# Second-hop slots of a two-layer relational aggregation bucketed by pairs of source tiles and halves of the relations, with 224 key columns in place of 448

## Chip, cores, metric

One core of a Trainium2 chip runs the whole program in one launch. The metric is the device time of that launch in microseconds; less is better. The kernel before takes 2360.25 us, the median of three runs (2357.38 to 2360.59).

## The reference, cut to what matters

A graph of 6250 nodes with 128 features and 106250 edges, sorted by destination, goes through three GCN layers, a log-softmax and a layer norm, then through two relational layers (four relations, a weight for each edge) and a last layer norm. The part that the change touches is the relational layer:

```python
def _rgcn_conv(x, src, dst, edge_type, edge_weight, W, root, bias):
    xj = x[src]
    m = jnp.zeros((xj.shape[0], W.shape[2]), dtype=x.dtype)
    for r in range(W.shape[0]):
        mask = (edge_type == r).astype(x.dtype)[:, None]
        m = m + mask * (xj @ W[r])
    m = m * edge_weight[:, None]
    out = jax.ops.segment_sum(m, dst, num_segments=x.shape[0])
    return out + x @ root + bias
h = jax.nn.relu(_rgcn_conv(x, src, dst, edge_type, ew, W1, root1, b1))
h = _rgcn_conv(h, src, dst, edge_type, ew, W2, root2, b2)
```

## The kernel before, in words

The program runs in order: degrees and edge keys; three GCN layers over dense adjacency blocks (layer 0 builds the 14 blocks, layers 1 and 2 read them back); a softmax and a norm; then two relational hops, `d` = 0 and 1, each a loop over 64 **parts**. A part is 13 tiles of 128 edges (1664 edges, sorted by destination, so that they reach at most WIN = 112 destination nodes). Work in the hops is ordered by semaphores alone: each engine runs its own list of instructions, and nothing is scheduled at run time.

**A part in a hop.** An edge of a part sits either in a slot or among the gathered rows. Slots: 36 buckets of 32 slots, bucket g holding edges whose source lies in tile g of 128 nodes; four buckets fill one slot tile, so there are BT = 9 slot tiles. Whatever doesn't fit (more than 32 in a bucket, or a source past tile 35) goes to OT = 5 tiles of rows gathered from DRAM. For each part:

- SP loads the part's list (which node of its tile each slot wants, broadcast to all partitions) and its records (`load_part`).
- VectorE (`part_step`) makes the one-hot `picks` from the list (`make_picks`), adds the window of three parts earlier (`add_window`), makes one one-hot row of KEYS = 4 x 112 = 448 columns (relation and destination) for each slot tile (`make_keys`), the low halves of the picked rows (`keep_low`) and the weighted one-hots of the gathered tiles (`make_hots`).
- TensorE runs three functions in this order: `pick` of part n, `key_sums` of part n-1, `close_window` of part n-2. `pick` multiplies the one-hots with the float16 high and low half of the node features (`x_parts`), 32 slots at a time into a quarter of the partitions, into PSUM banks `pa` 0, `pa` 1 and `pw` 0 (four slot tiles to a bank). `key_sums` sums the picked rows by key into `pc`. `close_window` multiplies the gathered rows with their one-hots, and the key sums with the four relation weights, into `pb`.
- ScalarE (`keep_picks`) scales each picked tile by its edge weights out of PSUM into the float32 tile `weighed` in SBUF (`weigh`) and copies that to float16 (`keep_high`); VectorE's `keep_low` subtracts the two. `pick` of the next part may write a bank as soon as `weigh` has read it (semaphore `weighed`).
- POOL gathers the rows of the OT tiles by indirect DMA.

The loop bodies hold four parts; `Step` carries the offsets. Half of the slot buffers are used by even parts, half by odd ones (`at.s`).

**Where the slots are made.** The edges are sorted into slots beside the GCN layers 1 and 2, on the engines' free time there. At the head of layer 1 VectorE runs `prepare_parts` (some twenty operations over all 832 edge tiles, each followed by a wait for itself, `then`), which writes the bucket number of every edge into `grp16`. Then, for each dense block of layer 1, `build_beside` runs five parts of `find_buckets` (a one-hot over buckets x 13 tiles, and a running sum `so_far`) and `keep_ranks` (three operations over the same width), before `scale_block` closes the block. TensorE takes one small product for each part (`rank_in_part`, L2024) between the seven pieces of its dense block (`dense_block`, L2047); it waits there for `so_far`. In layer 2 `move_edges` and `sum_slots` fill the slot tiles, ST = BT + OT = 14 of them.

Of the kernel before, what the change touches and what calls it, by code (L numbers as in the profile page):

```python
# [33 lines left out]
P = 128  # L34
N_NODES = 6250
N_EDGES = 106250
F = 128
R = 4
# [3 lines left out]
NODE_TILES = -(-N_NODES // P)  # L42
# [24 lines left out]

PT = 13
PARTS = TILES // PT
WIN = 112  # L70
BUCKETS = 36
CAP = 32
BT = BUCKETS * CAP // P
OT = 5
# [4 lines left out]
KEYS = R * WIN  # L79
LATE = PARTS - EARLY  # L80
# [121 lines left out]
def build(nc, x, src, dst, slots, first_dst, edge_type, weight, gcn_w, gcn_b, rel_w1, rel_w2,  # L202
# [9 lines left out]
    with ctx:  # L212
# [83 lines left out]
        own_p = sb("own_p", [P, 1])  # L296
# [72 lines left out]
        keys_hot = dis[:, 0:BT * KEYS].bitcast(F16).rearrange("p (s t n) -> p s t n", s=2, t=BT)  # L369
        at = BT * KEYS  # L370
# [3 lines left out]
        at += 2 * KEYS  # L374
        assert at <= NODES
        g16_all = g16[:, :, :, :].rearrange("p a t f -> p (a t f)")
        x_parts = g16_all[:, 0:2 * BUCKETS * F].rearrange("p (a t f) -> p a t f", a=2, t=BUCKETS)
        at = 2 * BUCKETS * F
# [3 lines left out]
        picks_kept = hT[:, at:at + 2 * BT * F].bitcast(F16).rearrange("p (s a t f) -> p s a t f", s=2, a=2, t=BT)  # L382
        at = ACC + 2 * NODES + 2 * BT * P
        recs = big[:, at:at + DEPTH * REC].rearrange("p (q n) -> p q n", q=DEPTH)
        assert at + DEPTH * REC <= NODE_TILES * GB
        spare = big[:, ACC + 2 * NODES:at].bitcast(F16)
        picks = spare[:, 0:2 * BT * P].rearrange("p (s n) -> p s n", s=2)
# [47 lines left out]

        X_CHUNKS = -(-BUCKETS // CT)

# [328 lines left out]
        def _(act):  # L766
# [205 lines left out]
            def bank_of_picks(u):  # L972
                return pa[:, u, :] if u < 2 else pw[:, 0, :]

            def weigh(d, at, u):

                act.wait_ge(hops.picked, at.count(BANKS, BANKS * (PARTS * d + 2) + u + 1))
                act.wait_ge(hops.low_made, at.count(BANKS, BANKS * PARTS * d + u + 1))
                for t in BANKED[u]:
                    a = activation(weighed[:, t, :], bank_of_picks(u)[:, (t % 4) * P:(t % 4 + 1) * P], ACT.Copy,  # L980
                                   scale=recs[:, at.q, 3 * ST + t:3 * ST + t + 1])
                a.then_inc(hops.weighed, 1)

            def keep_high(d, at, u):
                tiles = slice(BANKED[u][0], BANKED[u][-1] + 1)
                act.wait_ge(hops.weighed, at.count(BANKS, BANKS * (PARTS * d + 1) + u + 1))
                activation(picks_kept[:, at.s, 0, tiles, :], weighed[:, tiles, :], ACT.Copy).then_inc(hops.high_made, 1)
# [81 lines left out]
        def _(v):  # L1069
# [26 lines left out]
            then(v.tensor_scalar(own_p[:, :], w4_i[:, 0:1], 1.0 / DW, None, ALU.mult))  # L1096
# [110 lines left out]
            def make_picks(d, at):  # L1207
# [3 lines left out]
                v.tensor_scalar(picks[:, at.s, :], lists[:, at.s, :], own_p[:, 0:1], None, ALU.is_equal)\  # L1211
                 .then_inc(hops.picks_made, 1)
# [1020 lines left out]
```

## Time and profile before

| what | value |
| --- | --- |
| median of 3 runs | 2360.25 us |
| profiled execution, own time | 2357.04 us |
| its span | 2355.2 us |
| TensorE busy | 2111.9 us (90%) |
| VectorE busy | 1962.3 us (83%) |
| ScalarE busy | 1061.8 us (45%) |
| GpSimd busy | 753.8 us (32%) |
| mean granted TensorE clock | 0.952 of full speed |

The profiled execution is one run, 3.2 us below the median; the span is the part of it between the first and last instruction. Busy shares are averages over stages. In the timeline rows below stand the start and the duration in us, the engine (PE is TensorE, DVE VectorE, ACT ScalarE, POOL GpSimd), the line, the operation, output and inputs, the shape, how many instructions one row merges, and in brackets the idle time ahead of it with what ended it; a row's duration holds the last instruction's whole latency, so the time that work takes up is read from start to start. Rows by stage give the window, its length, then busy us and instructions of PE, PE's weight loads, DVE, ACT and POOL, the granted clock, the DMA share and GB/s. Rows by line end with the busy us in all and the mean ns of one. In the span GCN layer 1 lies from about 587 to 890 us, layer 2 up to about 1245 us, the first hop from about 1365 to 1815 us and the second from about 1870 to 2310 us.

### The profile page before, as it was taken

The page shows a single profiled execution, that of the slowest core. Times are in us where ns is not written, and L with a number is a line of the kernel's source. Part 1 is how long each engine was busy: PE and PEld are TensorE (multiplying, and loading weights), DVE is VectorE, ACT ScalarE, POOL GpSimd, SP SyncE. Part 2 cuts the span into 40 slices and gives each one's busy share as a digit, 9 for nine tenths or more (in the row PEclk, how much of TensorE's full clock was granted, in tenths as well). Part 3 has the DMA queues.
Part 4 walks back from the last instruction along what each step waited for, and adds up shares of the span by engine and source line. Part 5 has one row for each costly group of instructions (what it writes and reads, how often), then busy time and mean ns, then how long its engine had stood idle before and what let it go on. Part 6 is the DMA issues. An engine that isn't in the chain of part 4 may idle for free.

```text
span 2355.2 us, 65574 instructions
## 1 busy us (share of the span) xinstructions
PE 2111.9 (90%) x21504; PEld 1376.0 (58%) x21504; DVE 1962.3 (83%) x5366; ACT 1061.8 (45%) x2463; POOL 753.8 (32%) x757
## 2 busy tenths in 40 slices
PE   7589999998999996899994899999999799999992
PEld 6456666666444444455452367777774377777772
DVE  7699999995898896878788588888884488888885
ACT  0177777773000001000013656666665466666664
POOL 1101111110000000000002077777772277777770
PEclk9769999999999998999996999999999899999995
DMA  3024444446888883678732543333444433343331
GB/s 103 21 97 192 191 191 191 191 179 262 299 272 264 266 269 127 210 240 252 239 116 80 203 102 99 100 99 98 98 98 146 140 90 99 99 100 100 98 84 55
DMA packets 124399, 362.60 MB, mean 154 GB/s; under 512 B 46290, under 2 KB 54204, under 8 KB 122524
## 3 DMA queue, kind: packets, MB, share of 16 engines
q1 hardware_dynamic: 93340, 315.68, 39.3%
q0 software_dynamic: 21104, 43.69, 8.1%
q10 hardware_dynamic: 9872, 2.15, 0.5%
q8 instruction: 48, 0.79, 0.1%
q14 instruction: 35, 0.29, 0.0%
HBM read 251.73 MB, written 109.71 MB: 153 GB/s over the span
## 4 chain that ended last, share of the span: by engine, by line
PE 51%; DVE 27%; issue 17%; DVEq 2%; ACT 2%; POOL 0%; DMA 0%; ACTq 0%; POOLq 0%
PE pc L1830 19%; DVE kept L1420 8%; PE pb L1840 6%; PE pa L1817 5%; PE pb L1845 5%; PE pa L2047 4%; PE pw L1915 2%; DVE kept L1487 2%; PE pb L1915 2%; DVE kept L1415 2%; PE pa L1987 2%; DVE kept L1545 2%; DVE kept L1499 1%; DVE kept L1551 1%; DVEq L1420 1%
## 5 line engine op out<-in xcount | busy, mean ns | idle before, releaser
L708 POOL DMA_INDIRECT kept<-rel_table,big x640 | 652.9, 1020 | 361.1 <-issue 191.7
L2047 PE MATMUL pa<-big,g 128*128 128x448 f16 x2744 | 543.2, 355 | 4.8 <-issue 4.8
L1830 PE MATMUL pc<-dis,hT 128*128 128x448 f16 x2304 | 463.0, 356 | 3.9 <-DVE hT L1226 3.9
L2047 PEld LDWEIGHTS pa<-big,g 128*128 128x128 f16 x2744 | 263.4, 99 | 238.6 <-issue 11.9
L779 ACT ACTIVATE g<-pa,big 128x128 f32<-128x128 f32 x1024 | 278.2, 382 | 275.8 <-PE pa L1817 261.5
L1830 PEld LDWEIGHTS pc<-dis,hT 128*128 128x128 f16 x2304 | 216.4, 98 | 207.9 <-issue 6.1
L1219 DVE TENSOR_SCALAR dis<-iota,big 128x448 f16<-128x448 f16 x1152 | 327.5, 347 | 0.3 <-PE pc L1830 0.3
L1420 DVE TENSOR_SCALAR kept<-iota,kept 128x196 f16<-128x196 f16 x1568 | 317.6, 274 | 0.0
L1987 PE MATMUL pa<-big,g 128*128 128x448 f16 x1372 | 315.8, 353 | 0.8 <-POOL big L731 0.8
L1226 DVE TENSOR_TENSOR hT<-g,hT 128x512 f16<-128x512 f32 (+1 forms) x384 | 201.3, 550 | 107.6 <-ACT hT L779 107.5
L779 ACT ACTIVATE big<-pw 128x784 f32 (+2 forms) x245 | 190.6, 778 | 88.0 <-PE pw L2004 40.3
L779 ACT ACTIVATE big<-pb 128x784 f32 (+2 forms) x245 | 190.4, 777 | 60.9 <-PE pb L2004 46.9
L779 ACT ACTIVATE hT<-hT,bg (+1 forms) x42 | 28.0, 666 | 392.5 <-DVE hT L1410 392.5
L779 ACT ACTIVATE hT<-g 128x512 f16<-128x512 f32 (+1 forms) x384 | 199.6, 575 | 0.0
L1840 PEld LDWEIGHTS pb<-dis,kept 128*128 128x128 f32 x1280 | 162.8, 192 | 12.0 <-issue 0.5
L1233 DVE TENSOR_SCALAR dis<-iota,big 128x112 f32<-128x112 f32 x640 | 168.8, 352 | 0.0
L1987 PEld LDWEIGHTS pa<-big,g 128*128 128x128 f16 x1372 | 130.0, 97 | 65.8 <-POOL big L731 1.2
L1840 PE MATMUL pb<-dis,kept 128*128 128x112 f32 x1280 | 161.8, 273 | 0.0
L719 POOL TENSOR_TENSOR hT<-hT,dis (+1 forms) x28 | 41.7, 1488 | 361.1 <-ACT hT L779 361.1
L731 POOL TENSOR_TENSOR big<-big,ident 128x128 f16 (+3 forms) x56 | 26.4, 500 | 385.7 <-ACT big L779 385.7
L1817 PE MATMUL pa<-g,big 128*32 128x128 f16 x8192 | 140.0, 221 | 5.7 <-DVE big L1211 2.0
L2004 PE MATMUL pw<-kept 128*128 128x196 f16 x784 | 115.6, 268 | 26.3 <-DVE kept L1420 24.6
(288 smaller groups left out, 2611.4 us busy)
## 6 DMA issues: line engine op xcount, KB each, us to landing
big<-a_dram SPq DMA_DIRECT2D x196, 784.0 KB, 4.3
a_dram<-big SPq DMA_DIRECT2D x14, 5488.0 KB, 15.2
big<-list_dram SPq DMA_DIRECT2D x128, 288.0 KB
rel_table<-big SPq DMA_DIRECT2D x98, 256.0 KB, 2.0
kept<-rel_table,big POOLq DMA_INDIRECT x640
big<-rec_dram SPq DMA_DIRECT2D x128, 30.5 KB
out<-big SPq DMA_DIRECT2D x6, 448.0 KB
rec_dram<-kept ACTq DMA_DIRECT2D x64, 30.5 KB, 2.9
```

Of the source, the lines that this page charges most:

```text
L708: pool.indirect_dma_start(out=part_rows[:, at.q * OT + t, :], out_offset=None, in_=rel_tables[d], in_offset=bass.IndirectOffsetOnAxis(ap=r ...
L779: return act.activation(out_, in_, func, **kw)
L1219: hot = v.tensor_scalar(keys_hot[:, at.s, t, :], iota16[:, :], recs[:, at.q, ST + t:ST + t + 1], None, ALU.is_equal)
L1226: v.tensor_tensor(picks_kept[:, at.s, 1, tiles, :], weighed[:, tiles, :], picks_kept[:, at.s, 0, tiles, :], ALU.subtract).then_inc(hops.lo ...
L1233: hot = v.tensor_scalar(whots[:, at.s, t, :], iota[:, 0:WIN], recs[:, at.q, 2 * ST + n:2 * ST + n + 1], recs[:, at.q, 3 * ST + n:3 * ST + ...
L1420: hot = v.tensor_scalar(key_hot[t][:, r * 2 + h, :], iota16[:, 0:DKEYS], key_t[:, bass.ds(w0 * 2 + (r * 2 + h), 1)], None, ALU.is_equal)
L1817: mm = pe.matmul(bank[a * CAP:(a + 1) * CAP, (t % 4) * P:(t % 4 + 1) * P], picks[:, at.s, g * CAP:(g + 1) * CAP], x_parts[:, half, g, :], ...
L1830: mm = pe.matmul(pc[:, at.s, 0:KEYS], picks_kept[:, at.s, half, t, :], keys_hot[:, at.s, t, :], start=(t == 0 and half == 0), stop=(t == B ...
L1840: mm = pe.matmul(pb[:, at.s, 0:WIN], part_rows[:, at.q * OT + t, :], whots[:, at.s, t, :], start=(t == 0), stop=False)
L1845: mm = pe.matmul(pb[:, at.s, 0:WIN], wr[:, d, r, :], sums[:, at.s, r * WIN:(r + 1) * WIN], start=False, stop=(r == R - 1))
L1987: mm = pe.matmul(pa[:, s, 0:GB], g16[:, part, hi, :], a_blocks[:, s, hi, :], start=(part == 0 and hi == 0), stop=(part == 1 and hi == NODE ...
L2047: mm = pe.matmul(pa[:, s, 0:GB], g16[:, half, h, :], a_blocks[:, s, h, :], start=(h == 0 and half == 0), stop=(h == NODE_TILES - 1 and hal ...
```

## The change

Buckets are made of pairs of source tiles and halves of the four relations: 20 pairs (256 nodes each, 40 source tiles) x 2 halves = 40 buckets of 32 slots, BT = 10 slot tiles. The first 20 buckets hold relations 0 and 1, the last 20 relations 2 and 3, so the keys of one slot tile need only 224 columns. A slot may now want one of 256 nodes: there are two one-hots for it (`own_p` and `own_p` + 128), and `pick` sums four products in place of two. The gathered tiles go from 5 to 4 (ST stays 14). `weigh` scales the picked tile in place in PSUM, and `keep_high` and `keep_low` read it there; so `pick` of the next part waits for `low_made`. The bucket number takes five operations in `prepare_parts` where it took one. On the inputs of this run all edges fit: no part has more than 633 edges outside the slots before (of 640) or 502 after (of 512).

```diff
-BUCKETS = 36
+BUCKETS = 40
+PAIRS = BUCKETS // 2
...
-OT = 5
+OT = 4
...
+HALF_KEYS = KEYS // 2
...
-        weighed = g16_all[:, at:at + 2 * BT * F].bitcast(F32).rearrange("p (t f) -> p t f", f=F)
...
+        def bank_of_picks(u):
+            return pa[:, u, :] if u < 2 else pw[:, 0, :]
+
+        def weighed_tiles(u):
+            return bank_of_picks(u)[:, 0:len(BANKED[u]) * F].rearrange("p (t f) -> p t f", f=F)
...
                 act.wait_ge(hops.picked, at.count(BANKS, BANKS * (PARTS * d + 2) + u + 1))
-                act.wait_ge(hops.low_made, at.count(BANKS, BANKS * PARTS * d + u + 1))
                 for t in BANKED[u]:
-                    a = activation(weighed[:, t, :], bank_of_picks(u)[:, (t % 4) * P:(t % 4 + 1) * P], ACT.Copy,
-                                   scale=recs[:, at.q, 3 * ST + t:3 * ST + t + 1])
+                    picked = bank_of_picks(u)[:, (t % 4) * P:(t % 4 + 1) * P]
+                    a = activation(picked, picked, ACT.Copy, scale=recs[:, at.q, 3 * ST + t:3 * ST + t + 1])
...
-                activation(picks_kept[:, at.s, 0, tiles, :], weighed[:, tiles, :], ACT.Copy).then_inc(hops.high_made, 1)
+                activation(picks_kept[:, at.s, 0, tiles, :], weighed_tiles(u), ACT.Copy).then_inc(hops.high_made, 1)
...
-                v.tensor_scalar(picks[:, at.s, :], lists[:, at.s, :], own_p[:, 0:1], None, ALU.is_equal)\
-                 .then_inc(hops.picks_made, 1)
+                for which in range(2):
+                    pick = v.tensor_scalar(picks[at.s][:, which, :], lists[:, at.s, :], own_p[:, which:which + 1], None,
+                                           ALU.is_equal)
+                pick.then_inc(hops.picks_made, 1)
...
-                    hot = v.tensor_scalar(keys_hot[:, at.s, t, :], iota16[:, :], recs[:, at.q, ST + t:ST + t + 1],
+                    hot = v.tensor_scalar(keys_hot[:, at.s, t, :], iota16[:, 0:HALF_KEYS], recs[:, at.q, ST + t:ST + t + 1],
...
-                then(v.tensor_scalar(slot_i, rel_i[:, :], 9, None, ALU.logical_shift_right))
+
+
+                half16 = vals[:, :, 5]
+                then(v.tensor_scalar(slot_i, rel_i[:, :], 1, 1, ALU.logical_shift_right, ALU.bitwise_and))
+                then(v.tensor_copy(half16, slot_i))
+                then(v.tensor_scalar(slot_i, rel_i[:, :], 10, None, ALU.logical_shift_right))
+                then(v.scalar_tensor_tensor(half16, slot_i, float(PAIRS), half16, op0=ALU.is_ge, op1=ALU.max))
+                then(v.scalar_tensor_tensor(slot_f, half16, float(PAIRS), slot_i, op0=ALU.mult, op1=ALU.add))
...
-                    pe.wait_ge(hops.weighed, at.count(BANKS, BANKS * PARTS * d + u + 1))
-                    bank = pa[:, u, :] if u < 2 else pw[:, 0, :]
+                    pe.wait_ge(hops.low_made, at.count(BANKS, BANKS * PARTS * d + u + 1))
+                    bank = bank_of_picks(u)
                     for t in BANKED[u]:
-                        for half in range(2):
+                        for n in range(4):
+                            which, half = divmod(n, 2)
...
+                    of_half, n = divmod(t, BT // 2)
                     for half in range(2):
-                        mm = pe.matmul(pc[:, at.s, 0:KEYS], picks_kept[:, at.s, half, t, :], keys_hot[:, at.s, t, :],
-                                       start=(t == 0 and half == 0), stop=(t == BT - 1 and half == 1))
+                        mm = pe.matmul(pc[:, at.s, of_half * HALF_KEYS:(of_half + 1) * HALF_KEYS],
+                                       picks_kept[:, at.s, half, t, :], keys_hot[:, at.s, t, :],
+                                       start=(n == 0 and half == 0), stop=(n == BT // 2 - 1 and half == 1))
```

On TensorE, in the second of the four parts of a loop body (`pa` and `pw` hold the picks, `pc` the key sums, `pb` the window), the program before reads, with the semaphores that a row waits for:

```order
L1817 MATMUL pa<-g,big 32x128 [waits part_weighed]
L1817 MATMUL pa<-g,big 32x128 x31
L1811 REGISTER_ALU
L1817 MATMUL pa<-g,big 32x128 [waits part_weighed]
L1817 MATMUL pa<-g,big 32x128 x31
L1811 REGISTER_ALU
L1817 MATMUL pw<-g,big 32x128 [waits part_weighed]
L1817 MATMUL pw<-g,big 32x128 x7
L1828 REGISTER_ALU [waits part_sums_kept,part_low_made]
L1830 MATMUL pc<-dis,hT 128x448 [waits part_keys_made]
L1830 MATMUL pc<-dis,hT 128x448 x7
```

and the same place of the change:

```order
L1833 MATMUL pa<-g,big 32x128 [waits part_low_made]
L1833 MATMUL pa<-g,big 32x128 x63
L1826 REGISTER_ALU
L1833 MATMUL pa<-g,big 32x128 [waits part_low_made]
L1833 MATMUL pa<-g,big 32x128 x63
L1826 REGISTER_ALU
L1833 MATMUL pw<-g,big 32x128 [waits part_low_made]
L1833 MATMUL pw<-g,big 32x128 x31
L1845 REGISTER_ALU [waits part_sums_kept,part_low_made]
L1848 MATMUL pc<-dis,hT 128x224 [waits part_keys_made]
L1848 MATMUL pc<-dis,hT 128x224 x9
```

The picks grow from 72 to 160 instructions, each bank's first one waits for VectorE's low half in place of ScalarE's weighing, and the key sums go from 18 of 448 columns to 20 of 224.

On VectorE, in the same part (`hT` holds the high and low halves, `own_p` the node numbers; the list stands in `big`), the change reads:

```order
L1218 TENSOR_SCALAR dis<-big,own_p 128x1280 x2
L1247 REGISTER_ALU
L1249 ISA
L1249 TENSOR_TENSOR big<-big,pb 128x112
L1227 TENSOR_SCALAR dis<-iota,kept 128x224 x5
L1233 REGISTER_ALU
L1234 TENSOR_TENSOR hT<-pa,hT 128x512
L1227 TENSOR_SCALAR dis<-iota,kept 128x224 x5
L1233 REGISTER_ALU
L1234 TENSOR_TENSOR hT<-pa,hT 128x512
L1234 TENSOR_TENSOR hT<-pw,hT 128x256
L1241 TENSOR_SCALAR dis<-iota,kept 128x112 x4
```

The order of steps is that of before: there the first row was one instruction of 1152 columns, the key rows 4 and then 5 of 448 columns, the last low half 128 columns from SBUF, and the last row 5.

On VectorE in `prepare_parts`, between the subtraction of the parts' first nodes and the test for the window, the change reads:

```order
L1464 TENSOR_TENSOR kept<-dst_f,kept 128x832
L1471 TENSOR_SCALAR kept<-rel_i 128x832
L1472 CAST kept<-kept 128x832
L1473 TENSOR_SCALAR kept<-rel_i 128x832
L1474 SCALAR_TENSOR_TENSOR kept<-kept 128x832
L1475 SCALAR_TENSOR_TENSOR kept<-kept 128x832
L1476 TENSOR_SCALAR kept<-kept 128x832
```

Before, one row (L1460, a TENSOR_SCALAR from `rel_i`) stood where the five rows L1471 to L1475 now stand.

## Rows read from the trace of the kernel before

**Rows 1.** Busy time by stage: layer 1, then the first hop.

```profile
650.00:692.00 42.00, 38.27 (x207) 19.29 (x206) 37.90 (x53) 1.33 (x2) 3.21 (x2) 1.00 0.84 268
1500.00:1800.00 300.00, 300.00 (x4712) 217.37 (x4700) 254.44 (x834) 189.86 (x568) 216.77 (x213) 1.00 0.39 98
```

**Rows 2.** Timeline of TensorE over one part of the first hop.

```profile
1625.59 1.08 PE L1817 MATMUL pa<-g,big 128*32 128x128 f16 x64
1626.49 0.28 PE L1817 MATMUL pw<-g,big 128*32 128x128 f16 x8
1626.71 3.58 PE L1830 MATMUL pc<-dis,hT 128*128 128x448 f16 x18
1630.12 1.26 PE L1840 MATMUL pb<-dis,kept 128*128 128x112 f32 x10
1631.22 1.06 PE L1845 MATMUL pb<-dis,wr 128*128 128x112 f32 x8
1632.21 0.29 PE L1817 MATMUL pa<-g,big 128*32 128x128 f16 x8
```

**Rows 3.** Timeline of TensorE in layer 0: 196 columns, back to back.

```profile
301.54 0.51 PE L2004 MATMUL pw<-kept 128*128 128x196 f16 x4
301.88 0.50 PE L2004 MATMUL pb<-kept 128*128 128x196 f16 x4
```

**Rows 4.** Timeline of VectorE over the same part of the first hop.

```profile
1625.39 1.32 DVE L1233 TENSOR_SCALAR dis<-iota,big 128x112 f32<-128x112 f32 x5
1626.64 0.50 DVE L1211 TENSOR_SCALAR big<-big,own_p 128x1152 f16<-128x1152 f16 x1
...
1627.25 1.06 DVE L1219 TENSOR_SCALAR dis<-iota,big 128x448 f16<-128x448 f16 x4
1629.16 0.69 DVE L1226 TENSOR_TENSOR hT<-g,hT 128x512 f16<-128x512 f32 x1 [0.85 <-ACT hT L779]
1629.77 1.51 DVE L1219 TENSOR_SCALAR dis<-iota,big 128x448 f16<-128x448 f16 x5
1631.20 0.88 DVE L1226 TENSOR_TENSOR hT<-g,hT 128x512 f16<-128x512 f32 x2
```

**Rows 5.** Timeline of ScalarE over the same part.

```profile
1626.44 2.17 ACT L779 ACTIVATE g<-pa,big 128x128 f32<-128x128 f32 x8 [2.02 <-PE pa L1817]
1628.45 0.68 ACT L779 ACTIVATE hT<-g 128x512 f16<-128x512 f32 x1
```

**Rows 6.** Groups by line of VectorE, 587 to 1000 us.

```profile
L1492 DVE TENSOR_TENSOR_SCAN kept<-kept 128x468 f16<-128x468 f16 x64 | 72.4, 1132 | 2.2
L1506 DVE TENSOR_REDUCE kept<-kept 128x468 f16 (+1 forms) x64 | 64.1, 1001 | 7.6
L1487 DVE TENSOR_TENSOR kept<-iota,kept 128x468 f16<-128x468 f16 x64 | 41.5, 649 | 0.0
...
L1545 DVE TENSOR_TENSOR kept<-iota,kept 128x1664 f16<-128x1664 f16 x12 | 22.7, 1888 | 0.2
...
L1533 DVE TENSOR_TENSOR kept<-kept 128x832 f16<-128x832 f16 x2 | 5.9, 2930 | 0.1
...
L1531 DVE TENSOR_TENSOR kept<-kept 128x832 f32<-128x832 int32 x2 | 2.6, 1276 | 0.1
...
L1515 DVE TENSOR_TENSOR_SCAN kept<-kept 128x832 f16<-128x832 f16 x1 | 1.9, 1891 | 0.0
...
L1468 DVE CAST kept<-kept 128x832 f16<-128x832 int32 x1 | 1.6, 1567 | 0.0
...
L1530 DVE TENSOR_SCALAR kept<-rel_i 128x832 int32<-128x832 int32 x2 | 1.2, 594 | 0.2 <-DVE tiny L1525 0.2
```

**Rows 7.** Timeline of VectorE in layer 1: ends of two blocks.

```profile
649.55 0.68 DVE L1410 SCALAR_TENSOR_TENSOR hT<-pa,tiny,dis 128x448 f32 x1 [0.99 <-PE pa L2047]
670.61 0.68 DVE L1410 SCALAR_TENSOR_TENSOR hT<-pa,tiny,dis 128x448 f32 x1 [1.00 <-PE pa L2047]
```

**Rows 8.** Timeline of TensorE at layer 1's first small product.

```profile
612.90 0.23 PE L2024 MATMUL pc<-kept,before 128*128 128x36 f16 x1 [0.39 <-DVE kept L1492]
```

More of the change, by code:

```diff
@@ L374, in build @@
         at += 2 * KEYS
+        picks = [dis[:, at:at + BT * P].bitcast(F16).rearrange("p (a n) -> p a n", a=2)]
+        at += BT * P
         assert at <= NODES
@@ L377, in build @@
         x_parts = g16_all[:, 0:2 * BUCKETS * F].rearrange("p (a t f) -> p a t f", a=2, t=BUCKETS)
[L378 to L379 removed]
         at = (CHUNKS - 3) * CN
         picks_kept = hT[:, at:at + 2 * BT * F].bitcast(F16).rearrange("p (s a t f) -> p s a t f", s=2, a=2, t=BT)
+        recs = kept[:, DEPTH * OT * F:DEPTH * OT * F + DEPTH * REC].rearrange("p (q n) -> p q n", q=DEPTH)
         at = ACC + 2 * NODES + 2 * BT * P
[L384 to L385 removed]
+        assert at <= NODE_TILES * GB
         spare = big[:, ACC + 2 * NODES:at].bitcast(F16)
[L387 removed]
+        picks.append(spare[:, 0:2 * BT * P].rearrange("p (a n) -> p a n", a=2))
         lists = spare[:, 2 * BT * P:4 * BT * P].rearrange("p (s n) -> p s n", s=2)
@@ L1095, in _ @@
             then(v.tensor_copy(iota16[:, :], iota[:, 0:KEYS]))
-            then(v.tensor_scalar(own_p[:, :], w4_i[:, 0:1], 1.0 / DW, None, ALU.mult))
+            then(v.tensor_scalar(own_p[:, 0:1], w4_i[:, 0:1], 1.0 / DW, None, ALU.mult))
+            then(v.tensor_scalar(own_p[:, 1:2], own_p[:, 0:1], float(P), None, ALU.add))
             def make_hist_iota():
@@ L1225, in keep_low @@
                 v.wait_ge(hops.high_made, at.count(BANKS, BANKS * PARTS * d + u + 1))
-                v.tensor_tensor(picks_kept[:, at.s, 1, tiles, :], weighed[:, tiles, :], picks_kept[:, at.s, 0, tiles, :],
+                v.tensor_tensor(picks_kept[:, at.s, 1, tiles, :], weighed_tiles(u), picks_kept[:, at.s, 0, tiles, :],
                                 ALU.subtract).then_inc(hops.low_made, 1)
@@ L1465, in prepare_parts @@
                                             op0=ALU.is_lt, op1=ALU.add))
-                then(v.scalar_tensor_tensor(grp16, temp, float(NONE + 1), slot_i, op0=ALU.mult, op1=ALU.add))
-                then(v.tensor_scalar(slot_i, rel_i[:, :], 2, P - 1, ALU.logical_shift_right, ALU.bitwise_and))
+                then(v.scalar_tensor_tensor(grp16, temp, float(NONE + 1), slot_f, op0=ALU.mult, op1=ALU.add))
+                then(v.tensor_scalar(slot_i, rel_i[:, :], 2, 2 * P - 1, ALU.logical_shift_right, ALU.bitwise_and))
                 then(v.tensor_copy(vals[:, :, 3], slot_i))
-                then(v.tensor_scalar(slot_i, rel_i[:, :], R - 1, None, ALU.bitwise_and))
+                then(v.tensor_scalar(slot_i, rel_i[:, :], R // 2 - 1, None, ALU.bitwise_and))
                 then(v.scalar_tensor_tensor(vals[:, :, 4], slot_i, float(WIN), off_f, op0=ALU.mult, op1=ALU.add))
@@ L1513, in place_edges @@
                 then(v.scalar_tensor_tensor(over16, rank16, 0.0, over16, op0=ALU.is_equal, op1=ALU.add))
-                then(v.scalar_tensor_tensor(over16, grp16, float(NODE_TILES), over16, op0=ALU.is_lt, op1=ALU.mult))
+                then(v.scalar_tensor_tensor(over16, grp16, float(NONE), over16, op0=ALU.is_lt, op1=ALU.mult))
                 v.tensor_tensor_scan(over_so_far, mask16, over16, 0.0, ALU.mult, ALU.add).then_inc(over_ready, 1)
@@ L1817, in pick @@
                                 mm = pe.matmul(bank[a * CAP:(a + 1) * CAP, (t % 4) * P:(t % 4 + 1) * P],
-                                               picks[:, at.s, g * CAP:(g + 1) * CAP], x_parts[:, half, g, :],
-                                               start=(half == 0), stop=(half == 1))
+                                               picks[at.s][:, which, g * CAP:(g + 1) * CAP],
+                                               x_parts[:, half, g % PAIRS * 2 + which, :],
+                                               start=(n == 0), stop=(n == 3))
                     mm.then_inc(hops.picked, 1)
```

8 lines of the change are left out of this document (3 added, 5 removed).

## The prediction

> **What bounds the kernel now.** I read the stages first, then the timeline of one part on each engine, then the waits and the timeline of layer 1. Stage by stage, TensorE is busy for all of a window in the hop, at the full granted clock (1.00), while VectorE has idle time left (254 of 300 us) [rows 1]. The timeline of one part says why: pick (1625.59 to 1626.71, 1.12 us), key sums (to 1630.12, 3.41 us), gathered tiles (to 1631.22, 1.10 us), relation weights (to 1632.21, 0.99 us), then at once the next pick [rows 2]. That is 6.62 us a part with no gap, so in the hops TensorE's own work is the bound, 128 parts of it.
>
> In GCN layer 1, where the slots are prepared, it is otherwise. Two closes of a block lie 21.06 us apart, and each waits 1.0 us for TensorE [rows 7]; but TensorE is busy for only 38.27 of 42 us there [rows 1], because it waits in turn for the running sums of VectorE. The ring is: close a block, five finds and scans with four rank steps between them on VectorE, then TensorE's last piece of the block, then the next close. VectorE's work is on it except for the last rank step. At the head of the layer TensorE is already waiting (0.39 us) for the first scan [rows 8], which follows `prepare_parts` on VectorE, so that is on the path too.
>
> **The hops on TensorE.** Picks: 64 products take 0.90 us from start to start, 14.06 ns each, and the 72 take 1.12 us, so about 0.11 us goes for the change-over to the key sums [rows 2]. 160 at the same spacing make 2.25 + 0.11 = 2.36 us, +1.24. Key sums: 18 of 448 columns in 3.41 us are 189.4 ns each [rows 2]; four of 196 columns, each with weights of its own, start 0.34 us apart from the next four, 85 ns each [rows 3]. So weight loads don't hold products of this size up, and the line through both gives 96.6 ns at 224 columns: 20 make 1.93 us, -1.48. Gathered tiles: ten instructions in 1.10 us, eight after, 0.88 us, -0.22. Relation weights stay. Sum: 2.36 + 1.93 + 0.88 + 0.99 = 6.16 us a part, 0.46 less, and over 128 parts **-59 us**. The bounds on this alone are a line through the origin for the key sums (448 columns halved, 94.7 ns, 6.12 us a part) and the unit cost of the gathered tiles (110 ns, 6.43 us), which is nearer a product in float32 than this one; I take 96.6, since 196 columns is the nearest row.
>
> **What must stay under 6.16 us.** VectorE has in a part now: the pick one-hot and the window 0.61 us, nine key rows 1.06 and 1.43, three low halves 0.61 and 0.81 (1631.20 to the next 1632.01, one part after 1625.39), five gathered one-hots 1.25: 5.8 us, and 0.85 us of idle time before the first low half [rows 4]. After: a second pick one-hot (another 0.43, and 0.04 on each for 128 columns more), 1.12 with the window; ten key rows of half the width. Their price lies between half (0.14) and all (0.28) of one now; the 1152 columns of the pick in 0.50 against about 0.28 for 448 put the slope at 0.31 ns a column and the price at 0.21, 2.1 in all; low halves 1.42 x 1280/1152 = 1.57; four gathered one-hots 1.0. That sums to 5.8 us again, 5.1 to 6.5 with the bounds. So it hides behind TensorE, by 0.36 us only.
>
> The new wait: a bank is free for the next pick only when its low half is made. Followed from a pick's start: 0.90 us for two banks' products; 0.40 from the last product to ScalarE (32 end at 1626.04, the weighing starts at 1626.44); eight weighings in 2.01; 0.71 to the first low half [rows 2, 4, 5]; then 0.61, 1.05 for five key rows and 0.61 for the second low half. That is 6.29 us, and the next part needs that bank at 6.16 + 0.90 = 7.06. The wait is covered by 0.7 us. Its first bank is due at 6.16 and free at about 4.6; the third is later still. Weighing into PSUM instead of SBUF, and reading it back from there, no row shows; below, it is free or a gain that goes unused (ScalarE is not the bound); above, it eats that 0.7 us, and past it half of the excess lands on each part, since the ring closes over two. I take the present prices. Key sums wait for the low halves as they do now, right behind the pick. POOL's gathers get shorter. Lists grow by a ninth; their loads are issued as before, well over a period ahead.
>
> **The slots in layer 1.** 36 to 40 buckets make each of the five operations 52 columns longer. Scan: 1891 ns at 832 and 1132 at 468 columns, 2.09 ns each, +108 ns. Find: 1888 at 1664 and 649 at 468, 1.04 ns, +54 ns. Reduce: 54 by that slope, 111 by proportion to its 1001 ns; I take 100, as it costs far more than its width [rows 6]. The add is as wide, +54 by the find's slope; the multiply 0 to 54, I take 27. A block of five parts has five finds and scans and four of the rest on the ring: 5 x 162 + 4 x 181 = 1.53 us (1.24 to 1.69). Twelve such blocks, one of four parts and the last rank step: **+20 us** (16 to 22). The cover that TensorE's last piece gives to the fifth rank step stays (1.0 us idle against +0.18).
>
> `prepare_parts` gets four operations more: a shift like the row of 594 ns, a copy into every sixth float16 like the one of 1567, a two-input one with such an output like the one of 2930, and one that reads it like the one of 1276 [rows 6]; each also waits for itself. **+6.5 us** (6 to 9: TensorE stands idle some 7 us there, and may restart at the lower clock). Nothing hides it, since TensorE waits already.
>
> **The rest.** Four more tiles of node features to split before each hop, and a first round of the loop that has to pass the new wait: +3 us (1 to 6). Own time 2357.0 - 59 + 20 + 6.5 + 3 = 2327.5; the median of the runs stands 3.2 us above the profiled execution, so I put it at **2329 us**.
>
> **Rivals.**
> - *TensorE can't be fed at 14 ns for 160 products in a row.* The row shows 72 with their weight loads [rows 2], after 1.0 us of only eight slow instructions in which a queue can fill; nothing shows more. Place: the pick. It decides from 2.59 us a pick (the hops' gain is then 0.23 x 128 = 29.5 us, all of the costs), that is 16.7 ns for each of the 88 beyond 72. At 21 ns, half as much again, the pick takes 2.97 and the part 6.77 us: 2357 + 19 + 29.5 = 2406; at 28 ns 2484. For it: a part now has 108 products in 6.62 us, and would have 188 in less. Against it: the 64 are evenly spaced to the end.
>   The Trainium skill, page "Runtime: NRT & Kernel Launch", section "Instruction fetch mechanics", speaks of an issue floor of about 20 sequencer cycles for an instruction; with 1.2 GHz ("TensorE: Matmul & The Clock Gate", "Wait — 56ns, not 53.3ns?") that is by estimate 16.7 ns, 5.3 us for 160 products and their loads, a part of 9.1 us and some 350 us more in all. The trace does not agree for a burst: 144 instructions took 1.12 us, 7.8 ns each [rows 2].
> - *VectorE or the new wait becomes the bound.* Keys at 0.28 each, or low halves dearer out of PSUM, put VectorE at 6.3 to 6.5 us; a weighing of 0.40 us puts the wait at 6.4. At 6.45 us the hops give 22 us, less than the costs: 2365. For it: only 0.36 us of cover. Against it: a row of half the width at the same price is unlikely, and no wait but one lies in VectorE's part.
> - *The slot work in layer 1 is hidden after all*, so that only the hops count: 2301. Against it: the 1.0 us of idle time in a block is the ring's own and not slack [rows 7].
>
> **Chances.** Forecast (2312 to 2345, from 6.08 to 6.28 us a part and the bounds of layer 1): 0.57. Hidden slot work, about 2301: 0.07. VectorE or the wait, 2345 to 2380: 0.20. Feeding, 2385 to 2480: 0.16. The range 2300 to 2385 leaves out the feeding and the best of the hidden case. Within 0.2% (4.7 us, about what three runs of this kernel can tell from no change) I count the middle of the second rival: same 0.09; faster 0.69; slower 0.22.
>
> **What the changed profile would show.** Right: TensorE busy for all of a window in the hops, a part in about 6.16 us, 128 pick products of two banks in 1.8 us, 20 key sums in 1.93; an idle gap before VectorE's first low half; closes in layer 1 22.6 us apart; TensorE's first wait there near 7 us. Wrong: picks much longer than 2.4 us with TensorE evenly slow (feeding); gaps on TensorE ahead of a bank's first pick that VectorE ends (the wait); VectorE without any idle time in a part (VectorE); blocks still 21 us apart (hidden slots).

## The result, and the profile after

The changed kernel takes **2348.35 us** (median of 5 runs, 2342.36 to 2350.97), the kernel before on the same chip 2360.25 us: a ratio of 0.995 with a 95% interval of 0.9936 to 0.9965. It is faster, by 12 us where 31 were forecast. The execution that was profiled took 2348.54 us, 8.5 us less than the profiled one of before; its span is 2346.8 us, 8.4 us less.

Most of the forecast's steps can be read off the trace. Stages first (columns as in [rows 1]):

```profile
650.00:692.00 42.00, 36.31 (x195) 18.20 (x194) 38.32 (x49) 1.34 (x2) 3.54 (x2) 1.00 0.76 247
1500.00:1800.00 300.00, 298.25 (x9222) 284.13 (x9210) 267.79 (x949) 210.95 (x659) 181.93 (x185) 1.00 0.36 95
```

TensorE is still nearly always busy in the hop and VectorE has 32 us of 300 left. The 1.75 us that TensorE lacks here fall at the hop's end, outside the loop (rows further down); from 1500 to 1700 us, inside the loop, it counts as busy for 200.00 of 200 us. The busy time hardly shows short gaps, as each product counts as busy for some 0.2 us while the next starts 14 ns after it, so the loop has to be read row by row. Two parts of it, to set beside [rows 2]:

```profile
1694.54 1.97 PE L1833 MATMUL pa<-g,dis 128*32 128x128 f16 x128
1696.33 0.62 PE L1833 MATMUL pw<-g,dis 128*32 128x128 f16 x32
1696.88 2.09 PE L1848 MATMUL pc<-dis,hT 128*128 128x224 f16 x20
1698.81 1.06 PE L1859 MATMUL pb<-dis,kept 128*128 128x112 f32 x8
1699.71 1.06 PE L1864 MATMUL pb<-dis,wr 128*128 128x112 f32 x8
1700.69 2.17 PE L1833 MATMUL pa<-g,big 128*32 128x128 f16 x128
1702.65 0.66 PE L1833 MATMUL pw<-g,big 128*32 128x128 f16 x32
1703.24 2.09 PE L1848 MATMUL pc<-dis,hT 128*128 128x224 f16 x20
```

The first pick takes 2.34 us to the key sums, as forecast (2.36); the next, of the same size, 2.55. The weight loads of that second pick show what happens inside it:

```profile
1700.69 1.07 PEld L1833 LDWEIGHTS pa<-g,big 128*32 128x32 f16 x75
1701.91 0.78 PEld L1833 LDWEIGHTS pa<-g,big 128*32 128x32 f16 x53
```

After 75 loads none comes for 0.15 us (1701.76 to 1701.91), though VectorE had made the low half that the second bank waits for by 1700.65, before this pick began. After the gap the loads run at 14 ns again to the end. Read product by product, 36 of the 48 picks between 1450 and 1755 us have one such gap, 0.16 us on the mean, 35 of the 36 between the 66th and the 101st product. What runs short in it no row shows; the experiments narrow it down.

The trace of before has this gap too, in 3 of its 124 picks of 72, at the 69th to the 71st product, all in the second hop and with no packet of instructions near them. One such pick of before, 1.36 us to the key sums in place of 1.12:

```profile
1988.50 1.08 PE L1817 MATMUL pa<-g,big 128*32 128x128 f16 x64
1989.41 0.52 PE L1817 MATMUL pw<-g,big 128*32 128x128 f16 x8
1989.86 3.58 PE L1830 MATMUL pc<-dis,hT 128*128 128x448 f16 x18
```

Where TensorE's code stands in a straight line (the first parts of a hop, ahead of the loop, and the last, behind it) there are longer stalls. In the rows from the start of the first hop, `issue` in a bracket means that the profile shows nothing that the engine waited for:

```profile
1392.15 0.29 PE L1833 MATMUL pw<-g,dis 128*32 128x128 f16 x7
1394.16 0.56 PE L1833 MATMUL pw<-g,dis 128*32 128x128 f16 x25 [1.72 <-issue]
...
1398.68 0.57 PE L1833 MATMUL pa<-g,big 128*32 128x128 f16 x26 [0.38 <-issue]
```

And from its end:

```profile
1772.03 0.24 PE L1833 MATMUL pw<-g,dis 128*32 128x128 f16 x3
1772.86 0.62 PE L1833 MATMUL pw<-g,dis 128*32 128x128 f16 x29 [0.59 <-issue]
...
1783.38 1.86 PE L1833 MATMUL pa<-g,dis 128*32 128x128 f16 x120
1786.02 0.29 PE L1833 MATMUL pa<-g,dis 128*32 128x128 f16 x8 [0.79 <-issue]
```

The queue that brings instructions moved 64 packets of 16 KB in the whole run (queue, kind: packets, MB, share), 48 before:

```profile
q8 instruction: 64, 1.05, 0.2%
```

In 1450 to 1750 us, inside the loop, there is no such packet at all, so the short gaps there fall while nothing is brought in. The long stalls do go with these packets. Behind the first pick of each hop, the two hops have 13 stalls of 0.3 us or more with `issue` in the bracket on picks and key sums, 11.6 us in all, and each of the 13 ended 1.25 to 1.61 us after a packet had landed (the one of 1.72 us, for instance, ended at 1394.16, 1.49 us behind a landing at 1392.66). Four lie ahead of the loop, four behind it and five in the loop's first turn: code that runs for the first time, and not only straight code. The hops of the kernel before have no such stall.

The Trainium skill, page "Runtime: NRT & Kernel Launch", section "Instruction fetch mechanics", says that an engine's instructions are refilled in blocks of 16 KiB, that TensorE holds 128 KiB (2048 instructions), and that the cost of crossing a block is mostly hidden. The trace agrees on the block and, with four parts of about 400 instructions each that run without any fetch, is in line with the size. On the cost it differs here: the 13 stalls took 0.4 to 1.7 us each.

Layer 1 answers to [rows 7] and [rows 8] as forecast. Two closes, and TensorE's first small product, which waits for the first scan:

```profile
660.51 0.68 DVE L1418 SCALAR_TENSOR_TENSOR hT<-pa,tiny,dis 128x448 f32 x1 [0.82 <-PE pa L2066]
683.03 0.68 DVE L1418 SCALAR_TENSOR_TENSOR hT<-pa,tiny,dis 128x448 f32 x1 [0.82 <-PE pa L2066]
```

```profile
621.48 0.24 PE L2043 MATMUL pc<-kept,before 128*128 128x40 f16 x1 [7.06 <-DVE kept L1507]
```

Blocks are 22.52 us apart (21.06 before), and TensorE's wait at the head went from 0.39 to 7.06 us.

**Where the time went**, by the same marks in both traces: code ahead of layer 1 that the change doesn't touch +1.9 us (from run to run); `prepare_parts` +6.5 (the first close of layer 1 moves from 610.43 to 618.85, less the 1.9); from there to the last close of layer 2 +18.7; to the first pick +1.4 (now 1390.2, 28.5 later). Then the hops: the first gathered tile comes 16.8 us behind the first pick before and 18.2 now, and from the first to the last gathered tile it takes 418.1 us before and 399.1 now, in the second hop 17.0 and 19.9, and 412.9 and 392.9. The hops give 35 us in all, not 59. Between the hops and behind them -2.1. Together -8.4, the difference of the spans.

### The profile page after: what moved, and what is told of

Same layout as the page of the kernel before. It is cut to its first block, busy times and chain, and to the rows that moved or that the text cites. A ratio compares the mean times of both kernels' runs of the same rounds, so it can differ in the third digit from the quotient of the medians.

```text
span 2346.8 us, 88159 instructions
## 1 busy us (share of the span) xinstructions
PE 2072.9 (88%) x32772; PEld 1524.1 (65%) x32772; DVE 1978.5 (84%) x5499; ACT 1087.0 (46%) x2591; POOL 603.3 (26%) x629
## 4 chain that ended last, share of the span: by engine, by line
PE 50%; DVE 28%; issue 17%; ACT 2%; DVEq 2%; POOL 0%; ACTq 0%; DMA 0%; SPq 0%; POOLq 0%
PE pa L1833 11%; PE pc L1848 11%; DVE kept L1428 8%; PE pb L1864 5%; PE pb L1859 5%; PE pa L2066 4%; PE pw L1833 2%; PE pw L1934 2%; DVE kept L1502 2%; PE pb L1934 2%; DVE kept L1423 2%; PE pa L2006 2%; DVE kept L1560 2%; DVE kept L1514 1%; DVE kept L1566 1%
## 5 line engine op out<-in xcount | busy, mean ns | idle before, releaser
L717 POOL DMA_INDIRECT kept<-rel_table,kept x512 | 499.6, 976 | 477.8 <-DMA kept<-rec_dram 346.7
L788 ACT ACTIVATE pa<-pa,kept 128x128 f32<-128x128 f32 x1024 | 276.0, 355 | 263.3 <-PE pa L1833 261.5
L1848 PE MATMUL pc<-dis,hT 128*128 128x224 f16 x2560 | 268.0, 260 | 2.4 <-issue 2.0
L1227 DVE TENSOR_SCALAR dis<-iota,kept 128x224 f16<-128x224 f16 x1280 | 267.4, 289 | 0.0
L1234 DVE TENSOR_TENSOR hT<-pa,hT 128x512 f16<-128x512 f32 x256 | 175.7, 687 | 68.0 <-ACT hT L788 66.3
L788 ACT ACTIVATE hT<-pa 128x512 f16<-128x512 f32 x256 | 168.4, 658 | 0.0
L1241 DVE TENSOR_SCALAR dis<-iota,kept 128x112 f32<-128x112 f32 x512 | 143.5, 354 | 0.0
L1833 PE MATMUL pa<-g,dis 128*32 128x128 f16 x8192 | 133.8, 220 | 9.8 <-issue 6.9
L2023 PEld LDWEIGHTS pw<-kept 128*128 128x128 f16 x784 | 91.8, 150 | 68.5 <-DVE kept L1428 29.9
L1423 DVE TENSOR_TENSOR kept<-wr,kept 128x1024 f16<-128x1024 f16 x196 | 134.8, 688 | 1.4 <-PE pb L2023 1.4
```

Source lines behind the costliest of these rows:

```text
L717: pool.indirect_dma_start(out=part_rows[:, at.q * OT + t, :], out_offset=None, in_=rel_tables[d], in_offset=bass.IndirectOffsetOnAxis(ap=r ...
L788: return act.activation(out_, in_, func, **kw)
L1227: hot = v.tensor_scalar(keys_hot[:, at.s, t, :], iota16[:, 0:HALF_KEYS], recs[:, at.q, ST + t:ST + t + 1], None, ALU.is_equal)
L1234: v.tensor_tensor(picks_kept[:, at.s, 1, tiles, :], weighed_tiles(u), picks_kept[:, at.s, 0, tiles, :], ALU.subtract).then_inc(hops.low_ma ...
L1241: hot = v.tensor_scalar(whots[:, at.s, t, :], iota[:, 0:WIN], recs[:, at.q, 2 * ST + n:2 * ST + n + 1], recs[:, at.q, 3 * ST + n:3 * ST + ...
L1423: v.tensor_tensor(low_hot[:, t], low_iota, low_t[:, bass.ds(w0 * 2, 2 * QW)].unsqueeze(1).to_broadcast([P, P, 2 * QW]), ALU.is_equal)
```

## Experiments

Times beside a run's own number are those of the kernel before on the same chip. "A part" is the mean from one gathered tile to the next over 48 parts of the loop; the changed kernel has 6.29 us there.

**Bursts of 64.** The same instructions, the pick's banks between halves of the key sums:

```diff
+            def pick_and_key(d, at, before):
+                pick_bank(d, at, 0)
+                half_of_key_sums(d, before, 0)
+                pick_bank(d, at, 1)
+                half_of_key_sums(d, before, 1)
+                pick_bank(d, at, 2)
...
-                        pick(d, Step(c4, r + 2))
-                        key_sums(d, Step(c4, r + 1))
+                        pick_and_key(d, Step(c4, r + 2), Step(c4, r + 1))
```

> The same instructions on TensorE in another order: a bank's pick products (64, 64, 32) stand between halves of the key sums (10 products each) and the window's products, in place of 160 in a row. Theory (a queue of instructions runs dry inside a long burst, and fills again while slow products run): no gap in the picks, a part in the loop 6.16 to 6.20 us in place of 6.26, whole 2333 to 2339 us. Rival 1 (the supply of instructions is short on the mean, about 15.6 ns for each of 403 a part): a part stays at 6.26 us, 2345 to 2350. Rival 2 (the banks come later, so that ScalarE's and VectorE's work on them ends late): TensorE waits for VectorE, a part above 6.3, 2352 or more.

2416.29 us (before 2358.59, ratio 1.0242, 1.0225 to 1.026). A part takes 6.88 us, and no pick in the loop has a gap:

```profile
1692.88 1.08 PE L1833 MATMUL pa<-g,dis 128*32 128x128 f16 x64
1694.12 1.13 PE L1852 MATMUL pc<-dis,hT 128*128 128x224 f16 x10 [0.17 <-DVE hT L1234]
1695.18 1.08 PE L1833 MATMUL pa<-g,dis 128*32 128x128 f16 x64
1696.19 1.13 PE L1852 MATMUL pc<-dis,hT 128*128 128x224 f16 x10
1697.25 0.63 PE L1833 MATMUL pw<-g,dis 128*32 128x128 f16 x32
1697.81 1.15 PE L1875 MATMUL pb<-dis,kept 128*128 128x112 f32 x8
```

The gap goes, as the theory says, but the time is the second rival's (above 6.3 us, 2352 or more), and only a part of that has the rival's cause: each change of kind costs about 0.1 us, in either direction (64 products 1.01 us to the next row, where 64 x 14.06 ns are 0.90; ten key sums 1.06 where half of 1.93 is 0.97). With the added changes the rows sum to 6.67 us a part, 0.5 more than the parts of the changed kernel without a gap. On top of that the key sums now begin earlier in a part and wait for the low halves, as the second rival said, in the row with 0.17 us. The 0.5 us for changes was in none of the expectations.

**Sixteen empty instructions** in the slow stretch of each part:

```diff
                 mm.then_inc(hops.rows_used, 1)
+                for _ in range(16):
+                    pe.nop(nofuse=True)
```

> TensorE gets 16 empty instructions in each part behind the four gathered tiles, in the stretch where its products take 110 ns each. Theory (the supply is short only inside the burst of 160 products, and catches up in the slow stretches): the empty ones are covered, a part 6.25 to 6.30 us, whole 2345 to 2355. Rival (supply short on the mean, 15.6 ns for each instruction): 16 more cost 0.25 us a part, 32 us in all, about 2380, with more and longer gaps in the picks.

2348.03 us (one run), a part 6.30 us, and 44 gaps of 0.14 us on the mean between the same marks, where the changed kernel has 36 of 0.16. So the supply of instructions is not short on the mean: that would have cost 0.25 us a part. Together with the run before, the likely reading is that it is short inside a burst, after some 130 instructions or more (65 products and their weight loads), and catches up while slow products run. That is inferred from where the gaps come and go; no trace shows the supply itself.

**The loop takes four more parts**, so that two picks in place of six stand in straight code at a hop's end:

```diff
-                with pe.Fori(0, (LATE - 2) // DEPTH) as c4:
+                with pe.Fori(0, (LATE + 4 - 2) // DEPTH) as c4:
...
-                for i in range(LATE, PARTS + 2):
+                for i in range(LATE + 4, PARTS + 2):
```

> TensorE's loop takes four parts more, so that four fewer stand in straight code at the end of a hop. Theory (straight code is fetched in pieces of 16 KB that come late for a burst): the stalls of 0.8 and 1.0 us in the tail's picks at the end of the first hop go, in the second hop as much less; whole 2345 to 2347 us, 2 to 3 us below the changed kernel. Rival (stalls at the end come from waits for other engines): they stay, 2348.

2346.63 us (before 2358.59, ratio 0.9951, 0.9935 to 0.9968): not to be told from the changed kernel by its time. In the trace the two stalls are gone (the same stretch as the rows of the end above):

```profile
1768.61 2.01 PE L1833 MATMUL pa<-g,dis 128*32 128x128 f16 x128
1770.41 0.65 PE L1833 MATMUL pw<-g,dis 128*32 128x128 f16 x32
...
1781.14 2.15 PE L1833 MATMUL pa<-g,dis 128*32 128x128 f16 x128
1783.09 0.87 PE L1833 MATMUL pw<-g,dis 128*32 128x128 f16 x32
```

From the first pick of all to the last gathered tile it is 1.8 us less. At the end of the second hop it is otherwise: one stall of 1.17 us, in one of the two picks that are left in straight code, stands where the changed kernel has 0.48 and 0.49. So the stalls leave the code that the loop now runs again, and stay in what runs once; the run moved 52 packets in place of 64.

**The second bank's wait taken at the pick's start:**

```diff
+                pe.wait_ge(hops.low_made, at.count(BANKS, BANKS * PARTS * d + 2))
                 for u in range(BANKS):
-                    pe.wait_ge(hops.low_made, at.count(BANKS, BANKS * PARTS * d + u + 1))
+                    if u == 2:
+                        pe.wait_ge(hops.low_made, at.count(BANKS, BANKS * PARTS * d + u + 1))
```

> The wait for the second bank's low half is taken at the pick's start, together with the first bank's, so that none stands in the middle of the 128 products. Theory (feeding): the gap of 0.15 to 0.2 us near the 70th product stays, a part 6.26 us. Rival (the new wait in the stream makes the gap): the 128 products run through, 1.80 us each time, a part 6.16, whole about 2336.

2376.88 us (one run). Neither held on the time. About every fourth part now waits for VectorE ahead of the pick, and a part is 6.40 us:

```profile
1696.20 1.97 PE L1835 MATMUL pa<-g,big 128*32 128x128 f16 x128 [0.53 <-DVE hT L1234]
1697.99 0.62 PE L1835 MATMUL pw<-g,big 128*32 128x128 f16 x32
1698.55 1.71 PE L1850 MATMUL pc<-dis,hT 128*128 128x224 f16 x16
```

Between the same marks 15 of 48 picks still have a gap, in the 68th to the 104th product, with no wait in those 128; of the 12 picks behind a wait of TensorE, 11 have none (1.79 us for 128). So the wait in the stream doesn't make the gap, though this run has fewer gaps, and not only behind waits, which stays open; and the wait has no 0.9 us to spare. The rest of the loss lies in the straight code, where the stalls stand at other places and are longer, each again 1.3 to 1.6 us behind the landing of a packet (from this run's tail). Why they are longer, no run shows:

```profile
1770.25 0.41 PE L1835 MATMUL pw<-g,dis 128*32 128x128 f16 x16 [1.40 <-issue]
...
1784.90 0.78 PE L1835 MATMUL pw<-g,dis 128*32 128x128 f16 x27 [2.03 <-issue]
```

**The pick's two buffers changed places:**

```diff
-        picks.append(spare[:, 0:2 * BT * P].rearrange("p (a n) -> p a n", a=2))
+        picks.insert(0, spare[:, 0:2 * BT * P].rearrange("p (a n) -> p a n", a=2))
```

> The two buffers of the pick one-hots change places: even parts read big, odd parts dis. Theory (feeding): the gap goes by the place in the stream of instructions, not by the buffer: odd parts, now reading dis, are the long ones nearly always; total as the changed kernel. Rival (reads of big are slower, or collide with writes there): the parts that read big are the long ones, now the even ones.

2346.73 us (one run). In the changed kernel the odd parts, reading `big`, had a gap in 24 of 24 picks, the even ones in 12. Now the odd parts read `dis`, and they still have a gap in 24 of 24, the even ones in 17:

```profile
1673.13 2.15 PE L1833 MATMUL pa<-g,dis 128*32 128x128 f16 x128
...
1679.47 2.09 PE L1833 MATMUL pa<-g,big 128*32 128x128 f16 x128
...
1685.74 2.17 PE L1833 MATMUL pa<-g,dis 128*32 128x128 f16 x128
```

The gap goes by the place in the stream, not by the memory that is read. Why odd parts have it more often than even ones stays open.

**Only the high halves of the node features are picked** (80 products; the sums are less exact):

```diff
-                        for n in range(4):
+                        for n in (0, 2):
                             which, half = divmod(n, 2)
...
-                                               start=(n == 0), stop=(n == 3))
+                                               start=(n == 0), stop=(n == 2))
```

> The changed kernel with the low halves of the node features left out of the pick (80 products in place of 160, the sums are less exact). Theory (in the hops TensorE is the bound by a little only, VectorE with 5.8 us a part next): no gap in the picks, a part 5.75 to 5.95 us, VectorE without idle time, whole 2285 to 2310. Rival (the new wait for the low halves is what holds a part at 6.2): a part 6.1 to 6.3, 2335 to 2350. If neither is near, a part would be TensorE's own 5.0 us, about 2190.

2255.03 us (one run), a part 5.68 us: below the theory's 5.75 to 5.95 us, far from both others. TensorE stands idle in the hop, and what ends it is VectorE's low half (1500 to 1700 us; us in total, times, longest):

```profile
PE pa L1833 <- DVE hT L1234: 15.8, 35, 0.9
```

That could be the new wait or a VectorE that is late with all of its work. The same stretch of VectorE decides (columns as in [rows 1]):

```profile
1500.00:1700.00 200.00, 183.92 (x4100) 170.12 (x4103) 196.06 (x706) 157.41 (x493) 143.19 (x142) 1.00 0.44 109
```

```profile
DVE big L1218 <- issue: 3.5, 8, 0.5
DVE big L1218 <- PE pw L1833: 0.5, 1, 0.5
```

VectorE is busy for 196 of 200 us and never waits for ScalarE's copy there; nearly all of the rest is 0.44 us once in a turn of its loop, ahead of the first operation, where it reads the four parts' first nodes (`value_load`). So the theory had the mechanism right, VectorE is the next bound, and its price was too dear: 5.5 us a part and 0.1 for the loop, not 5.8. Below the 6.29 us of the changed kernel that leaves 0.6 us. The new wait isn't reached in this run, so its cover at 6.29 is 0.6 us or more.

**The kernel before with ranks over 40 buckets** (the loops, buffers and product of `find_buckets` and `keep_ranks`, 36 to 40; edges of the four extra buckets are sent on as before):

```diff
+RANKED = 40
...
-                                iota16[:, 0:BUCKETS].unsqueeze(2).to_broadcast([P, BUCKETS, PT]),
+                                iota16[:, 0:RANKED].unsqueeze(2).to_broadcast([P, RANKED, PT]),
...
+                then(v.scalar_tensor_tensor(over16, grp16, float(BUCKETS), over16, op0=ALU.is_ge, op1=ALU.max))
```

> The kernel before, with only its rank work in layer 1 done over 40 buckets in place of 36 (four buckets that stay unused, and one more operation at the head of layer 2 that puts their edges among the others). Theory (VectorE's work is all on the ring of layer 1): blocks 22.5 us apart in place of 21.06, and 17 to 22 us more in all, with 1 to 3 for the extra operation. Rival (rank work is hidden, and the changed kernel loses its time elsewhere): 0 to 4 us.

2377.47 us (before 2360.62, ratio 1.0073, 1.0058 to 1.0089), 17 us more, with the blocks of the changed kernel:

```profile
697.42 0.68 DVE L1411 SCALAR_TENSOR_TENSOR hT<-pa,tiny,dis 128x448 f32 x1 [0.82 <-PE pa L2049]
719.93 0.68 DVE L1411 SCALAR_TENSOR_TENSOR hT<-pa,tiny,dis 128x448 f32 x1 [0.83 <-PE pa L2049]
```

They are 22.51 us apart. The rank work costs what was forecast, and what the changed kernel lacks against the forecast is not there.

**A better version.** The slot number from four operations with contiguous outputs, and the longer loop:

```diff
-                half16 = vals[:, :, 5]
+                half, pair_i = in_kept(0, TILES), temp.bitcast(I32)
                 then(v.tensor_scalar(slot_i, rel_i[:, :], 1, 1, ALU.logical_shift_right, ALU.bitwise_and))
-                then(v.tensor_copy(half16, slot_i))
-                then(v.tensor_scalar(slot_i, rel_i[:, :], 10, None, ALU.logical_shift_right))
-                then(v.scalar_tensor_tensor(half16, slot_i, float(PAIRS), half16, op0=ALU.is_ge, op1=ALU.max))
-                then(v.scalar_tensor_tensor(slot_f, half16, float(PAIRS), slot_i, op0=ALU.mult, op1=ALU.add))
+                then(v.tensor_scalar(pair_i, rel_i[:, :], 10, None, ALU.logical_shift_right))
+                then(v.scalar_tensor_tensor(half, pair_i, float(PAIRS), slot_i, op0=ALU.is_ge, op1=ALU.max))
+                then(v.scalar_tensor_tensor(slot_f, half, float(PAIRS), pair_i, op0=ALU.mult, op1=ALU.add))
```

> The changed kernel with the slot number worked out in four operations with contiguous float32 outputs in place of five with strided float16 ones, and with TensorE's loop four parts longer. Theory: what VectorE saves ahead of layer 1 (a copy of 1.55 us, and half of one of 2.96) falls on the whole at full, 3 us; the loop gives 2 more: 2342 to 2345 us. Rival (hidden): as the changed kernel, 2348.

2342.99 us (before 2360.62, ratio 0.9924, 0.991 to 0.9938), as the theory had it. In the rows the slot number takes 3.8 us less; what the longer loop adds was not measured by itself, as the run with that loop alone could not be told from the changed kernel. Then the sum over the buckets in halves:

```diff
+                left = BUCKETS * PT
+                for f in range(2):
+                    v.wait_ge(rank_picked, at.count(3, f + 1))
+                    left //= 2
+                    v.tensor_tensor(ranks_t[:, 0:left], ranks_t[:, 0:left], ranks_t[:, left:2 * left], ALU.add)\
+                     .then_inc(rank_picked, 1)
```

> The version with the cheap slot number and the longer loop, and in layer 1 the sum over 40 buckets made of two additions of halves (260 and 130 columns of contiguous float16) and a sum over the 10 that are left, in place of one strided sum of 1.10 us. Theory (VectorE's rank work is on the ring of layer 1 at full): by the slopes of the rows of this layer the three take 0.75 to 0.9 us, 0.2 to 0.35 less a part, 1.0 to 1.7 us a block, 13 to 22 us in all: 2321 to 2330. Rival 1 (TensorE is the bound as soon as a block falls under 22 us): 5 us. Rival 2 (each operation that waits for the one before costs as much as it saves): 2343.

> As the run with two additions, with one only (260 columns, then a sum over 20). Theory: 0.27 and 0.6 us in place of 1.10, 0.2 less a part, 1 us a block, 13 us in all: 2330. Rival (waits eat it): 2343.

With two additions 2338.04 us (before 2360.66, ratio 0.9908, 0.9891 to 0.9924), with one 2338.64 (0.9909, 0.9893 to 0.9926): 4 to 5 us less than the version without, not 13 to 22. The intervals of these ratios overlap with that of the version without, so the times alone don't show the gain; the traces do: from the first close of layer 1 to the last of layer 2 it is 652.6 us without, 646.3 with two additions and 644.8 with one. The rows of one part with one addition show why it is no more:

```profile
669.80 0.43 DVE L1517 TENSOR_TENSOR kept<-kept 128x520 f16<-128x520 f16 x1
670.27 0.29 DVE L1522 TENSOR_TENSOR kept<-kept 128x260 f16<-128x260 f16 x1
670.70 0.62 DVE L1526 TENSOR_REDUCE kept<-kept 128x260 f16 x1
671.24 0.69 DVE L1501 TENSOR_TENSOR kept<-iota,kept 128x520 f16<-128x520 f16 x1
```

The addition is busy for 0.29 us, but the sum that waits for it starts 0.43 us behind it. From one find to the next it is 4.02 us, where the version without takes 4.17 (660.57 to 664.75); blocks are 21.95 us apart, 22.06 with two additions and 22.52 without. These are the fastest of the versions that pick both halves, 22 us under the kernel before; between one and two additions the times don't tell.

## Why the prediction came out as it did

**The step that failed: the size of the pick, "160 at the same spacing make 2.25 + 0.11 = 2.36 us".** The spacing is 14 ns, and a pick without a gap takes 2.34 to 2.36 us, but most picks have a gap. Summed from each pick's start to the key sums behind it, over both hops, picks took 152.4 us before and 335.8 after: +183.4, where 128 x 1.24 = 158.7 were forecast. Half of the 25 us too much is in 102 picks in the loop (2.48 us on the mean, 12.5 us), half in the 26 picks at the two ends of the hops, which I had priced like the rest, with +3 us for the first round (they took 45 us more than before, not 32, waits at a hop's start included in both). Of these ends the stalls behind instruction packets are shown; what makes the short gap in the loop is inferred, and its cause stays open. The hops gave 35 us in place of 59.

The time, 2348 us, lies in the band that the prediction kept for its second rival (2345 to 2380, 0.20), but from 1450 to 1755 us, in the loop, TensorE waits neither for VectorE nor for the new wait.

**The rival on feeding named the right place, and the wrong form.** That the supply of instructions is what runs short is shown for the long stalls and likely for the short gap. I let it decide only where TensorE would be evenly slow from the 72nd product on, at 21 or 28 ns, and looked for that. What came is one gap of 0.16 us, after which the rate is full again, and stalls of up to 1.7 us in code that runs for the first time. The 72 products of [rows 2] ended about where the gaps begin, and three picks in the second hop of before show one. The prediction read one part of the first hop ("The row shows 72", "nothing shows more"); a look at all the picks of before would have shown that the even spacing can break there. The forecast put nothing on it: the loop alone, 6.29 us a part, is past the upper end of its range for a part (6.28), and the stalls at the ends had no term. The rival counts 188 products in a part; there are 196 (160 + 20 + 8 + 8).

**What held.** Key sums 1.93 us (1696.88 to 1698.81; forecast 1.93, while 20 at the proportional 94.7 ns would be 1.89), gathered tiles 0.90 (0.88), relation weights 0.98. VectorE stays behind TensorE, with idle time ahead of the first low half. Weighing into PSUM costs the same: eight in 2.01 us before and in 2.02 after. The new wait's cover was put at 0.7 us; the run with the high halves alone shows 0.6 or more, the run with the wait moved 0.9 us ahead less than 0.9 in every fourth part. VectorE's margin was put at 0.36 us and is 0.6. Blocks of layer 1 22.6 apart: 22.52, +18.7 us where +20 was forecast; that the rank work causes it is shown by the run with 40 buckets alone. The added operations of `prepare_parts` +6.5: +6.5, with rows of 0.59, 1.55, 0.59, 2.96 and 1.30 us. TensorE's wait at the head, near 7: 7.06, and the granted clock was 0.51 between 621.4 and 627.4 us behind it, the lower level (1.2 GHz), without a later first close than forecast.

**The rivals that fell.** The slot work is not hidden. Neither VectorE nor the new wait is the bound, but VectorE is the next one, 0.6 us a part away.

## What to carry to other kernels

A rate read from a short burst holds for bursts of that length: before a burst of small products is lengthened, ask how many instructions in a row the trace shows at that rate, in all its bursts and not only in one, and price one short gap for each burst beyond it. Code that runs for the first time, outside a loop and in its first turn, is to be costed apart from the turns that follow: small instructions in a row stalled there for 0.4 to 1.7 us at a time, and not in the later turns. Breaking a burst up is no cure by itself, as each change between kinds of product has its price, and when one engine is relieved, the busy time of the others tells which is next, not only what ended the first one's wait.

## What the runs showed of the hardware that was not expected

- A change between the products of the pick, whose output is 32 partitions high, and full-width ones costs about 0.1 us in either direction; with six changes a part in place of two a part takes 0.5 us more.
- A stall of TensorE at instructions that run for the first time ended 1.25 to 1.61 us after a 16 KB packet of instructions had landed, in 13 stalls of 13.
- In a loop for which no instructions are brought in the gap inside 160 products in a row is 0.16 us on the mean and at most 0.22, and the loop's bursts of 64 show none, those of 72 in the kernel before one in 3 of 124.
- On VectorE a two-input operation of 832 columns takes 2.96 us from int32 and every sixth float16 into every sixth float16, and 1.03 us with contiguous int32 inputs and float32 output (the same step in the better version).
- An operation of 0.29 us on VectorE holds up the one that waits for it by 0.43 us from start to start.
